# Cross-attention and MX feed-forward on eight cores: the last pair in free banks, dense parts of the maxima, the weight clip on GpSimd, and a new order

## The chip, the cores and the metric

The kernel runs on all 8 cores of one Trainium2 chip. Each core computes 8 of 64 batches and holds all weights itself; nothing is exchanged between cores. The metric is the device time of the slowest core in microseconds (us), as the median of several executions.

The engines of a core are named as in the profile: PE is TensorE (matmuls and transposes; PEld is its weight load), DVE is VectorE, ACT is ScalarE, POOL is GpSimd, and SP is the queue that issues DMA transfers.

## The reference

What is computed, per core for 8 batches of 64 channels by 256 positions:

```
x  = x + attention(layernorm(x), ctx)        # 8 heads of 8 channels, rope on half of each head, softmax
x  = x + feed_forward(layernorm(x))          # over 256 positions, 1024 inner units

attention:    q = rope(Wq x + bq), k = rope(Wk ctx + bk), v = Wv ctx + bv
              out = Wo softmax(q k / sqrt(8)) v + bo
feed_forward: gate = q_act(x) q_w(w_gate)^T,  up = q_act(x) q_w(w_up)^T
              out  = q_act(silu(gate) * up) q_w(w_down)^T

q_act, q_w:   blocks of 32 along the last axis; scale = 2^(floor(log2(block maximum)) - 2);
              each element / scale is rounded to a tiny float and clipped (7.5 for q_act, 6.0 for q_w),
              then multiplied by scale again
```

The weights are quantised on the chip too: there are three of 1024 x 256 values, in six chunks of 128 x 1024.

## The kernel before, in words

Two batches of 64 channels fill the 128 partitions and make a pair; there are four pairs, 0 to 3.

*Attention.* A pair's x is normalised (`ln1_stats`, `ln1_moments`, `ln1_scales` on VectorE, `ln1_rstd`, `normalise_x` on GpSimd). `project_qk` (two halves) and `project_v` run on TensorE, and ScalarE evacuates them. Rope follows: `first_rotation` on VectorE for pair 0, `rope` in three steps on GpSimd for the others. q and k are then cut into three bf16 parts (`high_part`, `middle_part`, `cut_rest`, `cut_low`), and DMA stacks them: straight from SBUF for pair 0 (`load_first_tiles`), through a scratch in DRAM for the others (`parts_out`, `load_stack`). For each batch there are eight `scores` steps, and VectorE takes the negated row maxima (`head_max`) from two banks of PSUM. GpSimd cuts the batch's maxima into three bf16 parts in four small steps (`cut_max`): high, rest, middle, low. They lay in `nm` as the upper halves of f32 numbers, each in place of its own, so that TensorE read every second bf16. `turn_max` transposes them, ScalarE copies them, and a DMA puts them under q's stack as three more rows. Then `scores_t` computes the transposed scores with the maximum already taken off, ScalarE's `exp` reads them from two banks (T_BANK), and `pv` multiplies by v. `turn_out`, `invert_sums`, `divide`, `turn_back` and `project_out` make the attention's output, and `residual` adds x.

*Feed-forward.* A second norm (`ln2_...`), the quantising of x (`x_amax` to `x_quantise`; on GpSimd for pairs 0 to 2, on VectorE for pair 3), `turn_xq`; then for each of two halves of 512 units: `gate_up` into the banks M0 (gate) and M1 (up), `gate` (tanh, ScalarE), `silu` and `inner` (VectorE), the quantising (`inter_amax`, `inter_power`, `inter_inverse`, `inter_round` on VectorE, `inner_scale` and `inner_quantise` on GpSimd, for the halves of VECTOR_INNER on VectorE), `turn_iq` through the bank M2, and `evacuate_iq`. `down` takes both halves in eight matmuls into M2, and `finish` scales the result and adds x; `store_out` writes it.

*Weights.* Each of the six chunks goes through `weight_amax`, `weight_power`, `weight_inverse` (VectorE), `weight_scaled` (GpSimd), `weight_anchor` (ScalarE), the first stage of `weight_round` (a floor under the anchor) and `weight_add` (VectorE), `weight_subtract` (GpSimd), the second stage of `weight_round` (the clip of the rounded weights, VectorE), and `weight_quantised` (GpSimd). TensorE turns two chunks at a time (`turn_weights`) once both are quantised: gate, up, down.

*The order.* A table AT gives each instance of each function a step number. Each engine walks through the steps in turn and issues what is due in one, so that the table alone sets the order on every engine and in SP's queue. Engines wait for each other by semaphores. `take` makes TensorE wait until the last tenant of a bank has been read:

```python
def take(*banks, frees):
    for bank in banks:
        if bank in tenants:
            pe.wait_ge(*tenants[bank])
        tenants[bank] = frees
```

Of the kernel before, what the change touches and what calls it, by code (L numbers as in the profile page):

```python
# [51 lines left out]
NM = ("maximum", "rest", "high", "middle", "low")  # L52

# [55 lines left out]
    "evacuate_qk": (8, 9, 22, 24, 33, 34, 64, 70),
    "first_tiles": (25, 38),  # L110
    "high": (14, 31, 51, 81),
    "middle": (19, 35, 58, 97),
    "evacuate_v": (10, 13, 127, 167),
    "evacuate_max": (47, 63, 91, 113, 135, 158, 189, 205),
    "evacuate_o": (92, 110, 143, 159, 184, 208, 229, 244),
    "evacuate_back": (132, 181, 226, 255),
    "evacuate_xq": (194, 222, 256, 273),
    "gate": (197, 204, 227, 233, 258, 263, 275, 284),
    "evacuate_iq": (235, 243, 266, 270, 285, 286, 294, 296),
# [1211 lines left out]
```

## Time and profile before

| | us |
|---|---|
| three runs | 136.65, 136.79 (median), 137.01 |
| profiled execution | 137.09 |
| its span, slowest core (core 1) | 135.3 |
| spans of all eight cores | 132.3 to 135.3 |

| engine | busy us | share of the span |
|---|---|---|
| TensorE (PE) | 104.1 | 77% |
| VectorE (DVE) | 109.8 | 81% |
| ScalarE (ACT) | 81.3 | 60% |
| GpSimd (POOL) | 94.5 | 70% |

The profile is of one execution. In its timelines a row has the start, the length, the engine, the line of the code, the operation, what it writes and reads, how many instructions are merged in it, and in brackets how long the engine had been idle before it and what ended that. Lengths overlap a little at their ends, since engines are pipelined. Matmul records end where a model of the engine says.

### The profile page before, as it was taken

To read this page: it belongs to the slowest core of one execution; us is meant where nothing else is said; L and a number is where in the kernel's file an instruction comes from. 1 tells how busy PE (TensorE), PEld (TensorE's weight loads), DVE (VectorE), ACT (ScalarE), POOL (GpSimd) and SP (SyncE) were. 2 spreads that over 40 slices of the span, in tenths; PEclk is the share of its full clock that TensorE was granted. 3 is DMA by queue.
4 is the path that set the end of the run, shared out by engine and by line. 5 is a ranking of instruction groups with operands and counts; after the bars stand their busy time and mean duration, and the time that the engine had idled before them with its cause. 6 is when DMAs were issued, how large, how long until landed. Compare 5 with 4: busy or idle time off the path is not lost.

```text
span 135.3 us, 2282 instructions; the slowest of 8 cores (132.3 to 135.3 us)
## 1 busy us (share of the span) xinstructions
PE 104.1 (77%) x704; PEld 54.2 (40%) x704; DVE 109.8 (81%) x227; ACT 81.3 (60%) x154; POOL 94.5 (70%) x111
## 2 busy tenths in 40 slices
PE   0088679423689998999989999899999949495652
PEld 0066546111156334346533575443444523152330
DVE  5706997949897899699999898988969967999921
ACT  4023460940086889989979978889799621514120
POOL 7510379886999989999989885999777795155000
PEclk9999999955555999999999999999999995868655
DMA  4799404779474191348330400000000010001001
GB/s 107 154 322 255 140 7 85 185 220 208 97 246 127 27 202 43 95 126 171 62 113 0 116 8 0 0 8 4 0 2 7 0 39 0 0 0 39 12 32 39
DMA packets 13075, 11.16 MB, mean 82 GB/s; under 512 B 1531, under 2 KB 11387, under 8 KB 13063
## 3 DMA queue, kind: packets, MB, share of 16 engines
q1 hardware_dynamic: 12023, 10.61, 30.1%
q10 hardware_dynamic: 1040, 0.40, 1.5%
q8 instruction: 6, 0.10, 0.3%
q14 instruction: 6, 0.05, 0.1%
HBM read 7.21 MB, written 2.88 MB: 75 GB/s over the span
## 4 chain that ended last, share of the span: by engine, by line
PE 43%; DVE 24%; POOL 9%; issue 8%; ACT 7%; DMA 5%; ACTq 3%; DVEq 0%; POOLq 0%
DVE nm L888 10%; PE ps L610 8%; PE ps L594 8%; PE ps L568 7%; PE ps L582 6%; PE ps L670 5%; DMA k_stack<-parts_sb 5%; PE ps L688 3%; DVE q_stack L1049 3%; ACTq L457 2%; ACT probs L740 2%; ACT iq_t L776 2%; DVE w_am L1025 2%; PE ps L639 2%; POOL y L411 2%
## 5 line engine op out<-in xcount | busy, mean ns | idle before, releaser
L888 DVE TENSOR_REDUCE nm<-ps 128x2 f32<-128x512 f32 x64 | 40.9, 683 | 7.0 <-PE ps L568 6.7
L740 ACT ACTIVATE probs<-ps 128x512 f32<-128x512 f32 x64 | 36.1, 598 | 4.4 <-PE ps L582 2.9
L568 PE MATMUL ps<-k_stack,q_stack 96*128 96x256 bf16 x128 | 25.7, 299 | 7.6 <-DMA k_stack<-parts_sb 4.2
L582 PE MATMUL ps<-q_stack,k_stack 99*128 99x512 bf16 x64 | 22.8, 399 | 0.8 <-ACT probs L740 0.7
L568 PEld LDWEIGHTS ps<-k_stack,q_stack 96*128 96x128 bf16 x128 | 10.0, 103 | 22.4 <-DVE nm L888 7.9
L594 PE MATMUL ps<-probs,v_sb 128*32 128x256 f32 x256 | 18.0, 386 | 0.0
L610 PE MATMUL ps<-xn,w_attn_sb 128*128 128x256 f32 x16 | 8.9, 662 | 9.2 <-POOL xn L1129 9.2
L1217 POOL TENSOR_TENSOR w_r<-w_raw,w_anchor 128x1024 bf16<-128x1024 f32 x6 | 12.8, 2125 | 0.0
L1222 POOL TENSOR_TENSOR w_q<-w_r,w_pow 128x1024 bf16<-128x1024 bf16 x6 | 11.4, 1912 | 0.5 <-DVE w_r L1046 0.5
L1208 POOL TENSOR_TENSOR w_raw<-w_raw,w_inv 128x1024 f32<-128x1024 f32 x6 | 11.6, 1941 | 0.0
L803 ACT CAST parts_sb<-qk 128x768 bf16<-128x768 f32 (+1 forms) x8 | 5.8, 775 | 8.2 <-POOL qk L1159 6.9
L1124 POOL TENSOR_TENSOR rstd<-var,minus_half 128x1 f32<-128x1 f32 x4 | 2.6, 646 | 10.5 <-DVE var L881 10.5
L428 POOL TENSOR_TENSOR y<-inter,inv 128x512 f32<-128x512 f32 x6 | 6.4, 1060 | 4.6 <-DVE inv L976 4.5
L582 PEld LDWEIGHTS ps<-q_stack,k_stack 99*128 99x128 bf16 x64 | 6.1, 100 | 8.4 <-ACT probs L740 5.6
L610 PEld LDWEIGHTS ps<-xn,w_attn_sb 128*128 128x128 f32 x16 | 4.9, 327 | 11.4 <-issue 7.8
L817 ACT ACTIVATE tanh_sb<-ps 128x512 f32<-128x512 f32 x8 | 4.8, 598 | 7.2 <-PE ps L670 7.2
L594 PEld LDWEIGHTS ps<-probs,v_sb 128*32 128x32 f32 x256 | 6.3, 108 | 6.9 <-issue 3.7
L1180 POOL CAST nm<-nm 128x16 bf16<-128x16 f32 x16 | 6.9, 434 | 2.8 <-DVE nm L888 2.1
L610 PE MATMUL ps<-c_in,w_attn_sb 128*128 128x256 f32 x16 | 8.5, 633 | 0.0
L776 ACT COPY iq_t<-ps 128x512 bf16<-128x512 bf16 x8 | 4.7, 585 | 6.2 <-PE ps L679 6.1
L434 POOL TENSOR_TENSOR iq<-r,pow 128x512 bf16<-128x512 fp8e4 x6 | 6.4, 1074 | 2.2 <-DVE r L983 2.2
L688 PE MATMUL ps<-down_t,iq_t 128*128 128x256 bf16 x32 | 6.3, 361 | 1.7 <-ACT iq_t L776 1.5
(98 smaller groups left out, 215.8 us busy)
## 6 DMA issues: line engine op xcount, KB each, us to landing
parts_scratch<-parts_sb SPq DMA_DIRECT2D x12, 192.0 KB, 3.6
q_stack<-parts_scratch SPq DMA_DIRECT2D x12, 96.0 KB
k_stack<-parts_scratch SPq DMA_DIRECT2D x6, 192.0 KB
w_raw<-in_w_gate SPq DMA_DIRECT2D x2, 512.0 KB, 6.9
w_raw<-in_w_up SPq DMA_DIRECT2D x2, 512.0 KB, 6.7
w_raw<-in_w_down SPq DMA_DIRECT2D x2, 512.0 KB, 6.0
x_in<-in_x SPq DMA_DIRECT2D x4, 128.0 KB, 6.2
c_in<-in_ctx SPq DMA_DIRECT2D x4, 128.0 KB, 5.9
```

The costliest lines, as they stand in the source:

```text
L568: mm = nc.tensor.matmul(ps[:, S_BANK + hh, qt * T:(qt + 1) * T], q_stack[0:STACK_ROWS, slot, hh, tile, qt * P:(qt + 1) * P], k_stack[0:STA ...
L582: nc.tensor.matmul(ps[:, T_BANK + kt, :], k_stack[0:SHIFT_ROWS, slot, tile, kt * P:(kt + 1) * P], q_stack[0:SHIFT_ROWS, slot, :, tile, :], ...
L594: mm = nc.tensor.matmul(ps[32 * j:32 * j + 32, O_BANK, g * T:(g + 1) * T], v_sb[:, p % 2, kt, 8 * b + 4 * g + j, :], probs[:, quad % 2, j ...
L610: nc.tensor.matmul(ps[:, M0 + i // 2, (i % 2) * T:(i % 2 + 1) * T], w_qk[:, i, :], src, start=True, stop=True).then_inc(s_qkp, 1)
L688: mm = nc.tensor.matmul(m2_half, iq_t[:, i // 4, (i % 4) * P:(i % 4 + 1) * P], down_t[:, i, :], start=(i == 0), stop=(i == 7))
L740: nc.scalar.activation(probs[:, (n // 4) % 2, (n // 2) % 2, n % 2, :], ps[:, T_BANK + n % 2, :], ACT.Exp, scale=HD ** -0.5).then_inc(s_exp, 1)
L776: nc.scalar.copy(iq_t[:, n, :], m2_bf[:, 0:HALF]).then_inc(s_iqe, 1)
L888: nc.vector.tensor_reduce(nm[:, b, NM.index("maximum"), at:at + NQ], ps[:, S_BANK + n % 2, :].rearrange("p (q k) -> p q k", q=NQ), AX.X, A ...
L1180: return nc.gpsimd.tensor_copy(nm_as_bf16(b, to), nm[:, b, NM.index(name), :])
L1208: nc.gpsimd.tensor_tensor(blocks(chunk(w_raw, c)), blocks(chunk(w_raw, c)), spread(chunk(w_inv, c, SCALES), SCALES), ALU.mult).then_inc(s_ ...
L1217: nc.gpsimd.tensor_tensor(w_r[:, c % 2, :], chunk(w_raw, c), w_anchor[:, c % 2, :], ALU.subtract).then_inc(s_wr, 1)
L1222: nc.gpsimd.tensor_tensor(blocks(chunk(w_q, c)), blocks(w_r[:, c % 2, :]), spread(chunk(w_pow, c, SCALES), SCALES), ALU.mult).then_inc(s_w ...
```

## The change

1. `VECTOR_INNER` keeps only the last half of pair 3: the first half of that pair is scaled and quantised on GpSimd.
2. For that last half, gate and up go to the two T banks, which are free once all exponentials are done; its turned values go to the second S bank, free once all maxima are taken.
3. The last pair's `down` goes to the first S bank, in two parts of four matmuls (`down_last`), each due by itself and waiting for the evacuation of its own half.
4. The three parts of the maxima lie densely in a bf16 tile of their own (`nm_parts`), the rest in `nm_rest`.
5. The clip of the rounded weights is a GpSimd instruction (`weight_clip`).
6. Both norms: variance plus epsilon is computed on GpSimd, and the mean is subtracted from the moments directly, so that the step that negated it is gone.
7. The table AT is new throughout, and with it the order on all engines and in SP's queue.

```diff
-    "load_weights": (3, 8, 29, 30, 48),
-    "load_inputs": (4, 5, 6, 7),
+    "load_weights": (6, 7, 8, 9, 48),
+    "load_inputs": (3, 4, 5, 46),
...
-VECTOR_INNER = (2 * PAIRS - 2, 2 * PAIRS - 1)
+VECTOR_INNER = (2 * PAIRS - 1,)
...
-        nm = sb("nm", [P, 2, len(NM), NQ * HEADS])
+        nm = sb("nm", [P, 2, NQ * HEADS])
+        nm_rest = sb("nm_rest", [P, 2, NQ * HEADS])
+        nm_parts = sb("nm_parts", [P, 2, PARTS, NQ * HEADS], BF16)
...
+        def inner_bank(p, n, m):
+            return T_BANK + m if (p, n) == (LAST, 1) else M0 + m
+        def iq_turned(p, n):
+            return ps[:, S_BANK + 1, :].bitcast(BF16) if (p, n) == (LAST, 1) else m2_bf
+        def down_out(p):
+            return ps[:, S_BANK, 0:T] if p == LAST else m2_half
...
+                if (p, n) == (LAST, 1):
+                    pe.wait_ge(s_exp, 8 * BATCHES)
+                else:
+                    take(M0 + m, frees=(s_int if m else s_hg, 2 * p + n + 1))
...
+            def down_last(n):
+                pe.wait_ge(s_iqe, 2 * LAST + n + 1)
+                if n == 0:
+                    pe.wait_ge(s_max, 8 * BATCHES)
+                for i in range(4 * n, 4 * n + 4):
+                    mm = nc.tensor.matmul(down_out(LAST), iq_t[:, n, (i % 4) * P:(i % 4 + 1) * P], down_t[:, i, :],
+                                          start=(i == 0), stop=(i == 7), skip_group_check=True)
+                if n == 1:
+                    mm.then_inc(s_dn, 1)
...
-                nc.vector.tensor_scalar(minus_mean1[:, p, :], mv1[:, p, 0:1], -1.0, None, ALU.mult)
-                nc.vector.tensor_scalar(var1[:, p, :], mv1[:, p, 1:2], EPS, None, ALU.add).then_inc(s_var1, 1)
...
+            def ln1_var(p):
+                pool.wait_ge(s_mv1, p + 1)
+                nc.gpsimd.tensor_scalar(var1[:, p, :], mv1[:, p, 1:2], EPS, None, ALU.add).then_inc(s_var1, 1)
...
-                    dve.wait_ge(s_wr, c + 1)
-                    nc.vector.tensor_scalar(r, r, W_CLIP, -W_CLIP, ALU.min, ALU.max).then_inc(s_wclip, 1)
...
+            def weight_clip(c):
+                pool.wait_ge(s_wr, c + 1)
+                r = w_r[:, c % 2, :]
+                nc.gpsimd.tensor_scalar(r, r, W_CLIP, -W_CLIP, ALU.min, ALU.max).then_inc(s_wclip, 1)
```

What the new table does is seen at three places. First GpSimd around the first cut of maxima (`nm`, 16 elements wide). Before:

```order
L1208 TENSOR_TENSOR w_raw<-w_raw,w_inv 128x1024
L1171 TENSOR_TENSOR parts_sb<-qk_rest,parts_sb 128x2x256
L1124 TENSOR_TENSOR rstd<-var,minus_half 128x1
L1180 CAST nm<-nm 128x16
L1129 TENSOR_SCALAR xn<-x_in,minus_mean,rstd 128x256
L1184 TENSOR_TENSOR nm<-nm 128x16
L1180 CAST nm<-nm 128x16
L1184 TENSOR_TENSOR nm<-nm 128x16
L1148 TENSOR_TENSOR qk_cos<-qk_raw,tables_sb 128x512
L1152 TENSOR_TENSOR qk_sin<-qk_rot,tables_sb 128x512
L1159 TENSOR_TENSOR qk<-qk_cos,qk_sin 128x512
```

The same place now:

```order
L1172 TENSOR_TENSOR qk_cos<-qk_raw,tables_sb 128x512
L1190 TENSOR_TENSOR qk_rest<-qk,parts_sb 128x512
L1176 TENSOR_TENSOR qk_sin<-qk_rot,tables_sb 128x512
L1140 TENSOR_SCALAR var<-mv 128x1
L1195 TENSOR_TENSOR parts_sb<-qk_rest,parts_sb 128x2x256
L1183 TENSOR_TENSOR qk<-qk_cos,qk_sin 128x512
L1144 TENSOR_TENSOR rstd<-var,minus_half 128x1
L1206 CAST nm_parts<-nm 128x16
L1209 TENSOR_TENSOR nm_rest<-nm,nm_parts 128x16
L1212 CAST nm_parts<-nm_rest 128x16
L1215 TENSOR_TENSOR nm_parts<-nm_rest,nm_parts 128x16
L1149 TENSOR_SCALAR xn<-x_in,mv,rstd 128x256
```

The rotation of pair 2 (cos, sin, sum) has moved ahead of the cut, and the normalised x behind it.

Second, TensorE in the last two pairs, from the gate of pair 3's first half on (L670 and L685 are gate and up, L688, L717 and L706 are down, L679 and L697 turn the quantised half; the semaphores waited for stand in brackets). Before:

```order
L670 MATMUL ps<-gate_t,xq_t 128x512 [waits silu_done,xq_evacuated]
...
L670 MATMUL ps<-up_t,xq_t 128x512 [waits inter_ready]
...
L688 MATMUL ps<-down_t,iq_t 128x256 [waits xq_evacuated,iq_evacuated]
L688 MATMUL ps<-down_t,iq_t 128x256 x7
L670 MATMUL ps<-gate_t,xq_t 128x512 [waits silu_done]
...
L670 MATMUL ps<-up_t,xq_t 128x512 [waits inter_ready]
...
L679 MATMUL ps<-ident,iq 128x128 [waits out_ready,inter_quantised]
```

Now:

```order
L685 MATMUL ps<-gate_t,xq_t 128x512 [waits silu_done,xq_evacuated]
...
L685 MATMUL ps<-up_t,xq_t 128x512 [waits inter_ready]
...
L685 MATMUL ps<-gate_t,xq_t 128x512 [waits exp_done]
...
L717 MATMUL ps<-down_t,iq_t 128x256 [waits xq_evacuated,iq_evacuated]
L717 MATMUL ps<-down_t,iq_t 128x256 x7
L685 MATMUL ps<-up_t,xq_t 128x512 [waits exp_done]
...
L697 MATMUL ps<-ident,iq 128x128 [waits out_ready,inter_quantised]
```

The gate of the last half has moved ahead of pair 1's down and waits for the exponentials alone; its up still stands behind that down.

Third, the end of VectorE's program (hg is silu, inter the product, am2, pow2 and inv2 the block scales, y2 the scaling, r2 the rounding, iq the quantising, out_sb `finish`). Before:

```order
L953 SCALAR_TENSOR_TENSOR hg<-tanh_sb,ps 128x512
L428 TENSOR_TENSOR y2<-inter,inv2 128x512
L960 TENSOR_TENSOR inter<-hg,ps 128x512
L983 TENSOR_SCALAR r2<-y2 128x512
L964 TENSOR_REDUCE am2<-inter 128x16
L971 TENSOR_SCALAR pow2<-am2 128x16
L434 TENSOR_TENSOR iq<-r2,pow2 128x512
L976 TENSOR_SCALAR inv2<-pow2 128x16
L990 SCALAR_TENSOR_TENSOR out_sb<-ps,x2 128x256
L428 TENSOR_TENSOR y2<-inter,inv2 128x512
L983 TENSOR_SCALAR r2<-y2 128x512
L434 TENSOR_TENSOR iq<-r2,pow2 128x512
```

Now:

```order
L975 SCALAR_TENSOR_TENSOR hg<-tanh_sb,ps 128x512
L999 TENSOR_SCALAR inv2<-pow2 128x16
L982 TENSOR_TENSOR inter<-hg,ps 128x512
L987 TENSOR_REDUCE am2<-inter 128x16
L994 TENSOR_SCALAR pow2<-am2 128x16
L999 TENSOR_SCALAR inv2<-pow2 128x16
L439 TENSOR_TENSOR y2<-inter,inv2 128x512
L1006 TENSOR_SCALAR r2<-y2 128x512 x2
L1013 SCALAR_TENSOR_TENSOR out_sb<-ps,x2 128x256
L445 TENSOR_TENSOR iq<-r2,pow2 128x512
```

The scaling and the quantising of the half before the last are gone from VectorE, and pair 2's `finish` has moved from ahead of the last scaling to between the last rounding and the last quantising.

## Rows read from the trace of the kernel before

**Rows 1.** Windows: busy us (instructions) of each engine, clock, DMA share, GB/s

```profile
core 1: us, PE busy (x) PEld busy (x) DVE busy (x) ACT busy (x) POOL busy (x), PEclk, DMA share, GB/s
31.60:102.12 70.52, 65.44 (x513) 32.08 (x514) 63.39 (x122) 56.99 (x109) 63.25 (x70) 0.91 0.30 76
117.59:129.32 11.73, 7.51 (x38) 3.86 (x38) 11.36 (x27) 3.35 (x7) 4.14 (x4) 0.71 0.06 22
```

**Rows 2.** Timeline of TensorE, 10 to 34 us: start, length, engine, line

```profile
10.82 1.06 PE L619 MATMUL ps<-w_attn_sb,c_in 128*128 128x128 f32 x4
...
22.90 0.91 PE L568 MATMUL ps<-k_stack,q_stack 96*128 96x256 bf16 x4
...
29.59 1.03 PE L568 MATMUL ps<-k_stack,q_stack 96*128 96x256 bf16 x4 [3.04 <-DMA k_stack<-parts_sb]
31.83 1.03 PE L568 MATMUL ps<-k_stack,q_stack 96*128 96x256 bf16 x4 [1.20 <-DMA k_stack<-parts_sb]
```

**Rows 3.** Timeline of all engines around the first cut of maxima

```profile
31.60 0.33 POOL L1180 CAST nm<-nm 128x16 bf16<-128x16 f32 x1 [1.75 <-DVE nm L888]
31.78 1.21 DVE L1025 TENSOR_REDUCE w_am<-w_raw 128x32 f32<-128x1024 f32 x1
...
32.70 0.20 POOL L1180 CAST nm<-nm 128x16 bf16<-128x16 f32 x1
32.91 1.22 DVE L405 TENSOR_TENSOR w_raw<-w_raw,w_anchor 128x1024 f32<-128x1024 f32 x1
32.98 1.22 POOL L1184 TENSOR_TENSOR nm<-nm 128x16 bf16<-128x16 f32 x1
...
34.16 1.09 POOL L1148 TENSOR_TENSOR qk_cos<-qk_raw,tables_sb 128x512 f32<-128x512 f32 x1
34.30 0.27 PE L629 MATMUL ps<-ident,nm 128*48 128x128 bf16 x1 [1.44 <-issue]
...
36.43 1.26 POOL L1159 TENSOR_TENSOR qk<-qk_cos,qk_sin 128x512 f32<-128x512 f32 x1
```

**Rows 4.** Groups by line and shape: count | busy us, mean ns | idle before

```profile
L888 DVE TENSOR_REDUCE nm<-ps 128x2 f32<-128x512 f32 x64 | 40.9, 683 | 7.0 <-PE ps L568 6.7
...
L1217 POOL TENSOR_TENSOR w_r<-w_raw,w_anchor 128x1024 bf16<-128x1024 f32 x6 | 12.8, 2125 | 0.0
...
L1046 DVE TENSOR_SCALAR w_r<-w_r 128x1024 bf16<-128x1024 bf16 x6 | 3.3, 554 | 0.0
...
L1129 POOL TENSOR_SCALAR xn<-x_in,minus_mean,rstd 128x256 f32<-128x256 f32 x4 | 2.2, 552 | 0.4 <-PE ps L610 0.2
...
L1225 POOL MEMSET ones<- 128x1024 bf16 x1 | 1.0, 951 | 0.3 <-POOLq L1318 0.3
...
L880 DVE TENSOR_SCALAR minus_mean<-mv 128x1 f32<-128x1 f32 x4 | 0.6, 148 | 0.1
...
L1232 POOL CAST ident<-ident_f 128x128 bf16<-128x128 f32 x1 | 0.3, 289 | 0.1
```

**Rows 5.** Timeline of all engines, 100 to 104 us

```profile
100.21 1.91 POOL L1222 TENSOR_TENSOR w_q<-w_r,w_pow 128x1024 bf16<-128x1024 bf16 x1
...
103.15 0.61 PE L700 MATMUL ps<-ident,w_q 128*128 128x128 bf16 x8
```

**Rows 6.** Timeline of VectorE at 97 us

```profile
97.75 1.03 DVE L1046 TENSOR_SCALAR w_r<-w_r 128x1024 bf16<-128x1024 bf16 x1
```

**Rows 7.** Timeline of all engines, 117 to 133 us: the last pairs

```profile
119.86 1.92 PE L688 MATMUL ps<-down_t,iq_t 128*128 128x256 bf16 x8
...
123.90 0.89 DVE L428 TENSOR_TENSOR y<-inter,inv 128x512 f32<-128x512 f32 x1
124.30 0.40 PE L679 MATMUL ps<-ident,iq 128*128 128x128 bf16 x4 [1.01 <-POOL iq L434]
...
126.44 0.69 DVE L434 TENSOR_TENSOR iq<-r,pow 128x512 bf16<-128x512 fp8e4 x1
...
130.75 1.86 PE L688 MATMUL ps<-down_t,iq_t 128*128 128x256 bf16 x8 [0.77 <-ACT iq_t L776]
```

More of the change, by code:

```diff
@@ L50 @@
 SLOTS = 4
-NM = ("maximum", "rest", "high", "middle", "low")
 BLOCK = 32
@@ new lines @@
+    "project_v": (23, 26, 128, 158),
+    "turn_max": (46, 66, 88, 115, 139, 155, 180, 206),
+    "turn_out": (123, 163, 214, 241),
+    "turn_back": (135, 172, 218, 250),
+    "project_out": (143, 182, 222, 251),
+    "turn_xq": (185, 211, 253, 265),
+    "gate_up": (190, 193, 204, 205, 219, 225, 228, 232, 254, 257, 261, 266, 269, 270, 273, 277),
+    "turn_iq": (226, 236, 256, 259, 280, 282, 290, 291),
+    "down": (246, 274, 284, 292, 293),
+    "turn_weights": (101, 119, 168, 175, 230, 239),
@@ L104 @@
     "exp": (
[3 rows of a table removed]
-    ),
[L109 to L119, printed above, removed]
@@ L120 @@
-    "evacuate_weights": (107, 121, 175, 186, 239, 245),
[3 rows of a table added]
+    ),
+    "evacuate_qk": (9, 10, 22, 24, 31, 35, 57, 60),
+    "first_tiles": (26, 38),
+    "high": (19, 32, 48, 78),
+    "middle": (23, 37, 53, 97),
+    "evacuate_v": (25, 36, 133, 164),
+    "evacuate_max": (46, 66, 89, 116, 140, 156, 181, 207),
+    "evacuate_o": (85, 117, 144, 160, 185, 202, 222, 239),
+    "evacuate_back": (137, 173, 219, 250),
+    "evacuate_xq": (188, 215, 253, 266),
+    "gate": (195, 208, 220, 232, 256, 263, 270, 275),
@@ new lines @@
+    "ln2_moments": (160, 186, 235, 254),
+    "ln2_var": (166, 189, 236, 254),
+    "x_amax": (172, 199, 238, 257),
+    "x_scaled": (178, 204, 241, 261),
+    "x_round": (179, 205, 243, 263),
+    "x_quantise": (180, 206, 250, 264),
+    "silu": (200, 209, 221, 234, 258, 267, 274, 280),
+    "inner": (202, 211, 226, 236, 262, 269, 275, 282),
+    "inter_amax": (204, 213, 237, 241, 265, 270, 276, 283),
+    "inner_scale": (215, 228, 247, 249, 269, 273, 282, 286),
+    "inter_round": (219, 232, 250, 251, 273, 277, 287, 288),
@@ new lines @@
+    "inner_quantise": (220, 233, 251, 257, 275, 279, 288, 290),
+    "finish": (249, 279, 289, 293),
+    "w_add": (43, 55, 110, 126, 164, 175),
+    "w_round": (42, 49, 53, 81, 99, 136, 119, 140, 145, 199, 171, 213),
+    "w_anchor": (33, 47, 92, 112, 131, 157),
+    "normalise_x": (3, 15, 22, 46),
+    "rest": (34, 51, 91),
+    "low": (38, 59, 100),
+    "normalise_x2": (170, 198, 238, 256),
+    "w_scaled": (24, 31, 85, 106, 114, 148),
+    "w_subtract": (47, 69, 120, 130, 182, 190),
+    "w_quant": (53, 94, 153, 159, 208, 222),
@@ L728, in _ @@
                 for p in due(step, "down"):
-                    down(p)
+                    if p < LAST:
+                        down(p)
+                    else:
+                        down_last(p - LAST)
                 for i in due(step, "turn_weights"):
@@ L1058, in _ @@
                     ln1_moments(p)
-                for p in due(step, "ln1_scales"):
-                    ln1_scales(p)
                 for p in due(step, "invert"):
@@ L1070, in _ @@
                     ln2_moments(p)
-                for p in due(step, "ln2_scales"):
-                    ln2_scales(p)
                 for p in due(step, "x_amax"):
@@ L1172, in cut_low @@
                                         ALU.subtract).then_inc(s_low[p], 1)
-            def nm_as_bf16(b, name):
-                return nm[:, b, NM.index(name), :].bitcast(BF16)[:, 1::2]
-            def nm_round(b, name, to):
-                return nc.gpsimd.tensor_copy(nm_as_bf16(b, to), nm[:, b, NM.index(name), :])
-            def nm_subtract(b, first, second, to):
-                return nc.gpsimd.tensor_tensor(to, nm[:, b, NM.index(first), :], nm[:, b, NM.index(second), :],
-                                               ALU.subtract)
             def cut_max(p, b, stage):
                 n = 2 * p + b
+                maximum, rest = nm[:, b, :], nm_rest[:, b, :]
+                high, middle, low = (nm_parts[:, b, r, :] for r in range(PARTS))
                 if stage == 0:
@@ L1271, in _ @@
                     weight_subtract(c)
+                for i in due(step, "w_round"):
+                    if i % 2 == 1:
+                        weight_clip(i // 2)
                 for c in due(step, "w_quant"):
```

173 lines of the change are left out of this document (71 added, 102 removed), and 24 rows, old and new, of the table AT.

## The prediction

> **What bounds the kernel now.** I read three views of the trace, in this order: the busy time by stretch, the timeline at the places where one engine holds up the next, and the groups of instructions by shape for the prices.
>
> The stretches [rows 1] show two regimes. From 31.60 to 102.12 us everything is nearly full: TensorE is busy for 65.44 of 70.52 us, VectorE for 63.39 and GpSimd for 63.25. TensorE has the attention there in a fixed order, so that at most its idle 5 us could be won. GpSimd is idle for 7.27 us. From 117.59 to 129.32 us VectorE alone is full, 11.36 of 11.73 us, while GpSimd is busy for 4.14. After that TensorE and ScalarE finish one pair with nothing beside them.
>
> The timeline at the start of the attention [rows 2] shows TensorE waiting 3.04 and 1.20 us for a k stack in the DMA queue. Then comes the turn of the first maxima at 34.30 [rows 3]. It follows GpSimd, which cuts these maxima into three parts from 31.60 to 34.20, after 1.75 us of waiting for VectorE's last maximum.
>
> **The change part by part.** Three places matter: the first cut of maxima, the weights on GpSimd, and the last pair.
>
> First cut of maxima. Two weight loads, w_up's second half and w_down's first, are issued ahead of the first stacks instead of between them, so that the waits of 3.04 and 1.20 us for the k stacks should go. What is late next? First, the value projection of two pairs moves behind the second q/k projection, where TensorE has no gap; before, it ran from 10.82 in two bursts, the first of 1.06 us [rows 2], in a wait for the normalised x. Two such bursts put the first scores 1.4 to 2.0 us later than 22.90. With 0.65 us for each of eight maxima (683 ns is the mean, [rows 4]) and 1.13 us for a weight maximum among them (31.78 to the next start at 32.91, [rows 3]), the eighth maximum comes at 31.3 to 32.0, against 31.5 before. Second, GpSimd does three rotation steps (34.16 to 37.69, 3.5 us, [rows 3]) ahead of the cut instead of behind it. It had 1.75 us free there, so it reaches the cut at 33.3 at the latest, and at some 32.6 if earlier waits are filled too. With 1.2 us for the cut itself, and up to 1.0 more if VectorE's addition of w_raw and w_anchor falls on it, the turn of the maxima starts at 33.9 to 35.4. I take 34.4, against 34.30. So the stall on DMA goes and GpSimd's chain takes its place: 0.1 lost at this point, between -0.4 and +1.1. What is gained is that GpSimd then has the 3.5 us of rotation behind it, less the 0.55 of a normalised x that now follows the cut: 2.95 us ahead.
>
> Dense parts of the maxima. A cut step of 16 elements takes 0.20 to 0.33 us unless VectorE's addition covers it [rows 3]. The strided write has no visible share in 0.20, so I book nothing; 0.1 us each for 32 steps is the most, hidden but for the first four.
>
> LayerNorm's small steps. VectorE loses two instructions of 0.15 us per norm (L880, [rows 4]); GpSimd gets one, between the 0.10 that such a step can hardly undercut (half of the smallest cut step) and the 0.33 of the largest. On the chain they cancel: nothing. On GpSimd's load I count 0.2 each, for two of them between the cut and the last weight chunk.
>
> The clip on GpSimd. VectorE loses six instructions of 0.55 us [rows 4], 3.3 us of a full engine. GpSimd gets six of 1024 elements, which the trace doesn't show there. From below: filling 1024 elements takes 0.95 us. From above: the subtraction of 1024 with two inputs takes 2.12. The nearest row is the scaling of x, also one input and two operations, 0.55 us for 256 elements [rows 4]. How much of that is per element? The cast of 128 elements takes 0.29 and one of 16 takes 0.20 [rows 3, 4], 0.8 ns an element; at that rate 0.34 of the 0.55 is fixed and a clip takes 0.34 + 0.82 = 1.16; if only 0.20 is fixed, 1.6. I take 1.2, six times 7.2 us. The Trainium skill speaks against the move: in GPSIMD Engine Reference, § 4.1 Engine selection, elementwise work belongs on VectorE, though work with one input is said to run near line rate on GpSimd. As an estimate from that page's 1.03 cycles at 1.2 GHz (§ 3.1), 1024 elements are 0.88 us and a start; by it the six would be about 6.5 us and the slip below nothing.
>
> Is there room for them? The last chunk of w_q ended at 102.12 and TensorE turned it at 103.15 [rows 5], 1.0 us later. It would now end at 102.12 + 0.1 + 7.2 + 0.4 - 2.95 = 106.9, less what GpSimd recovers of its 7.27 idle us. It must recover 3.7 of them to be in time. I hold that for just possible, since it waited for VectorE, which has 3.3 us less to do. I book a slip of 0.3 us, between -0.8 (VectorE's relief lets TensorE make up some of its idle time) and the first rival below.
>
> There is a second price. A cut step took 1.22 us at 32.98 while VectorE added w_anchor from 32.91 [rows 3], and one clip took VectorE 1.03 us at 97.75 [rows 6] against the mean of 0.55. So the two engines hold each other up. The Trainium skill has this as an exclusive lock on a port pair (SBUF — State Buffer, § Who interferes with whom); the first of these rows agrees. The clip is gone from VectorE, but the floor of w_anchor and the addition stay and meet a fuller GpSimd: at worst the 0.48 us that the clip of 97.75 lost, twelve times, 5.8 us, against the 3.3 freed. I book nothing, since VectorE's additions took 1.2 us beside a GpSimd that was nearly full already.
>
> The last pair. Of VectorE's 27 instructions between 117.59 and 129.32, the scaling and quantising of the first half of pair 3 (0.89 and 0.69; to the next start 0.81 and 0.60, [rows 7]) go to GpSimd, which is idle for 7.6 of these 11.73 us [rows 1]: -1.4. Down 3, 1.86 us at 130.75 [rows 7], stood behind the last evacuation; its first half now runs beside that: -0.9. The gate of the last half has its own bank and stands ahead of down 1; but its up still stands behind down 1 (1.92 us at 119.86), and so do the turns of pair 2, the second of which ran at 124.30. Down 2 then ends some 0.6 later, and out 2, which stood ahead of the last scaling on VectorE, now stands right ahead of the last quantising: +0.6. The output projection of pair 3 no longer waits for the turn of xq 2, but VectorE then waits for GpSimd's norm with nothing in between, and the next gate waits for the same silu as before: nothing. Sum: -1.4 - 0.9 + 0.6 = -1.7, between -2.6 and -0.3.
>
> Together: 0.1 + 0.3 - 1.7 = -1.3. The profiled execution took 137.09 us around its span of 135.3, 0.30 above the median 136.79 of the three runs. That gives 135.8 for a profiled execution and **135.5 for the median**.
>
> **The rivals.** *GpSimd becomes the bound* (slower). If a clip takes 2.12, the six are 12.7 us, and the last w_q ends at 112.4 less what is recovered. With 5 of the 7.27 it is 107.4: TensorE waits 4.2 us at the turn of w_down, and the last pairs stand behind it. 136.79 + 0.1 + 4.2 - 1.7 = 139.4. With a clip of 1.6 it is 104.3, 1.1 late: 136.3. It decides from 1.8 us a clip, or from 1.2 with less than 2 us recovered. For it: GpSimd had 63.25 of 70.52 us full already. Against it: one input, and the cast's 0.8 ns an element.
>
> *A new wait takes the last pair's gain* (no change). Out 2 ahead of the last quantising waits for down 2, which waits for GpSimd's iq of pair 2, and GpSimd now has pair 3 as well. If this chain slips by another 1.3 us, 136.8 remains. For it: the turn at 124.30 had waited 1.01 for GpSimd. Against it: GpSimd's 7.6 idle us.
>
> *VectorE was the bound of the middle* (faster). Then its 3.3 us less come through up to some 2 of TensorE's 5 idle us: 133.5.
>
> *The code doesn't get its early loads to bear*: the stacks are late all the same; then the cut is late too, by up to 1 us, and 136.5 remains.
>
> **How the numbers follow.** Forecast 0.50, 134.2 to 136.3. VectorE bound 0.10, below that. No change, from either of its causes, 0.16, 136.4 to 137.2. GpSimd bound 0.24, 137.2 to 139.4. So faster by over 0.3% (0.41 us, about what a measurement can tell here) 0.60, same 0.16, slower 0.24. The range leaves out a tenth at each end: 133.9 to 138.3.
>
> **What would show it.** Right: the clip's group on GpSimd at 1.0 to 1.4 us; the waits on DMA k_stack gone, with the first turn of maxima at 34 to 35; the last w_q by 103; from the end of the last quantising to the last out 2.4 us instead of 3.3. Wrong: a clip over 1.8; TensorE waiting at the turns of weights; VectorE waiting over 1 us ahead of out 2; a first turn of maxima after 35.5.

## The result: slower by 5%, and the profile after

| | us |
|---|---|
| changed kernel, four runs | 143.24 to 145.66, median 144.28 |
| kernel before, on the same chip | 136.64 to 137.01, median 136.72 |
| ratio | 1.052, 95% interval 1.044 to 1.061 |
| profiled execution; its span (core 1) | 143.60; 141.8 |

Executions at a lower granted clock take longer (one kernel below took 154.13 us with its cores at 0.64 to 0.72, and 138.75 to 140.18 with them at 0.86 to 0.90), so ratios leave them out. The forecast was 135.5, with a range up to 138.3. I compare traces by milestones, the times at which the same event comes in the two timelines:

| us from the start of the span | before | after | lag |
|---|---|---|---|
| first normalised x ends | 7.17 | 7.96 | 0.8 |
| second projection starts | 14.78 | 16.11 | 1.3 |
| first scores | 22.90 | 24.00 | 1.1 |
| first turn of the maxima | 34.30 | 36.50 | 2.2 |
| first turn of weights | 58.53 | 60.98 | 2.5 |
| last w_q ends | 102.12 | 107.72 | 5.6 |
| residual of pair 3 | 112.25 | 118.13 | 5.9 |
| last out starts | 132.66 | 139.18 | 6.5 |

So 0.8 us are lost by the first normalised x, 2.2 by the first cut of the maxima, and 3.4 more until the last w_q; the last pair, which was to win 1.7, loses 0.6. The first 0.8 are nearly all one instruction. Before and after (timelines):

```profile
6.62 0.55 POOL L1129 TENSOR_SCALAR xn<-x_in,minus_mean,rstd 128x256 f32<-128x256 f32 x1
```

```profile
6.72 1.24 POOL L1149 TENSOR_SCALAR xn<-x_in,mv,rstd 128x256 f32<-128x256 f32 x1
```

The groups of the changed kernel by line and shape (count | busy us, mean ns | idle before) show what grew:

```profile
L1234 POOL TENSOR_SCALAR w_r<-w_r 128x1024 bf16<-128x1024 bf16 x6 | 6.2, 1040 | 0.2
L1149 POOL TENSOR_SCALAR xn<-x_in,mv,rstd 128x256 f32<-128x256 f32 x4 | 5.3, 1325 | 0.4 <-POOL rstd L1144 0.2
L1163 POOL TENSOR_SCALAR xn<-x,mv,rstd 128x256 f32<-128x256 f32 x4 | 5.1, 1286 | 0.7 <-POOL rstd L1158 0.4 <-PE ps L697 0.2
L1140 POOL TENSOR_SCALAR var<-mv 128x1 f32<-128x1 f32 x4 | 1.2, 295 | 7.3 <-DVE mv L908 7.3
...
L416 DVE TENSOR_TENSOR w_raw<-w_raw,w_anchor 128x1024 f32<-128x1024 f32 x6 | 8.4, 1408 | 0.0
L1065 DVE TENSOR_SCALAR w_anchor<-w_anchor 128x1024 bf16<-128x1024 bf16 x6 | 4.2, 703 | 0.0
L1006 DVE TENSOR_SCALAR r<-y 128x512 fp8e4<-128x512 f32 x8 | 4.5, 577 | 0.6 <-POOL y L439 0.6
```

The clip takes 1.04 us, 0.16 less than I took. But the scaling of the normalised x, 552 ns in [rows 4], takes 1325 and 1286, though it moves the same 256 elements: only its operation and one operand had changed. And three groups of VectorE that nobody touched are longer, as the same groups of the kernel before show:

```profile
L405 DVE TENSOR_TENSOR w_raw<-w_raw,w_anchor 128x1024 f32<-128x1024 f32 x6 | 7.3, 1220 | 0.1
L983 DVE TENSOR_SCALAR r<-y 128x512 fp8e4<-128x512 f32 x8 | 3.8, 470 | 0.2 <-POOL y L428 0.2
L1043 DVE TENSOR_SCALAR w_anchor<-w_anchor 128x1024 bf16<-128x1024 bf16 x6 | 2.8, 472 | 0.0
```

These three alone are 3.2 us more on VectorE (8.4 + 4.2 + 4.5 against 7.3 + 2.8 + 3.8), as much as the 3.3 that the clip freed there.

The window from the first cut of the maxima to the end of the last w_q answers to the first of [rows 1] (columns as there):

```profile
35.36:107.72 72.36, 64.81 (x507) 31.65 (x508) 60.07 (x107) 56.46 (x108) 66.04 (x76) 0.91 0.31 76
```

GpSimd is idle for 6.3 us of the first stretch where it was idle for 7.3, with more to do, so the stretch is longer. VectorE, with 3.3 us of clip gone, is idle for 12.3 us instead of 7.1: what it was relieved of turned into waiting.

The first cut of the maxima (timeline of all engines) answers to [rows 3]:

```profile
31.07 0.40 POOL L1140 TENSOR_SCALAR var<-mv 128x1 f32<-128x1 f32 x1
31.42 1.23 DVE L416 TENSOR_TENSOR w_raw<-w_raw,w_anchor 128x1024 f32<-128x1024 f32 x1
31.44 2.21 POOL L1195 TENSOR_TENSOR parts_sb<-qk_rest,parts_sb 128x512 bf16<-128x512 f32 x1
...
33.62 1.25 POOL L1183 TENSOR_TENSOR qk<-qk_cos,qk_sin 128x512 f32<-128x512 f32 x1
34.83 0.56 POOL L1144 TENSOR_TENSOR rstd<-var,minus_half 128x1 f32<-128x1 f32 x1
35.36 0.19 POOL L1206 CAST nm_parts<-nm 128x16 bf16<-128x16 f32 x1
...
36.50 0.27 PE L639 MATMUL ps<-ident,nm_parts 128*48 128x128 bf16 x1 [5.08 <-issue]
```

The long waits for the first k stacks are gone, as forecast. But GpSimd comes to the cut without a gap at 35.36, while TensorE waits 5.08 us.

The last pair (timeline) answers to [rows 7]:

```profile
120.44 1.23 POOL L1163 TENSOR_SCALAR xn<-x,mv,rstd 128x256 f32<-128x256 f32 x1 [0.18 <-PE ps L697]
121.71 0.42 DVE L952 TENSOR_REDUCE am<-xn 128x8 f32<-128x256 f32 x1 [2.42 <-POOL xn L1163]
...
133.64 0.69 DVE L439 TENSOR_TENSOR y<-inter,inv 128x512 f32<-128x512 f32 x1
134.25 0.75 DVE L1006 TENSOR_SCALAR r<-y 128x512 fp8e4<-128x512 f32 x2
134.75 1.16 POOL L445 TENSOR_TENSOR iq<-r,pow 128x512 bf16<-128x512 fp8e4 x1 [1.78 <-DVE r L1006]
...
135.38 1.08 DVE L445 TENSOR_TENSOR iq<-r,pow 128x512 bf16<-128x512 fp8e4 x1
135.96 1.16 PE L697 MATMUL ps<-ident,iq 128*128 128x128 bf16 x8 [0.96 <-POOL iq L445]
137.25 1.89 PE L706 MATMUL ps<-down_t,iq_t 128*128 128x256 bf16 x8
139.18 0.42 DVE L1013 SCALAR_TENSOR_TENSOR out_sb<-ps,x 128x256 f32<-128x256 f32 x1 [2.72 <-PE ps L706]
```

VectorE stands still for 2.42 us for the norm. At the end both halves of iq become ready within 0.6 us, both are turned in one piece (x8), and the two parts of down run back to back (x8, 1.89 us) as the whole did before; yet from the end of the last quantising to the last out it is 2.72 us instead of 3.34.

From the residual of pair 3 to the end of the last quantising, before and after (columns as in [rows 1]):

```profile
112.25:129.32 17.07, 11.49 (x54) 5.28 (x52) 16.38 (x41) 5.58 (x10) 5.44 (x7) 0.70 0.04 15
```

```profile
118.13:136.46 18.33, 11.20 (x56) 5.12 (x56) 15.36 (x38) 5.27 (x10) 10.47 (x11) 0.75 0.03 10
```

VectorE is nearly full in both. It is busy for 1.0 us less after the change and idle for 2.3 more (0.69, then 2.97), and the wait for the norm alone is 2.42.

### The profile page after: what moved, and what is told of

The parts are those of the page before. It is cut to its first block, busy times and chain, and to the rows that moved or that the text cites. A ratio compares the mean times of both kernels' runs of the same rounds, so it can differ in the third digit from the quotient of the medians.

```text
span 141.8 us, 2272 instructions; the slowest of 8 cores (140.2 to 141.8 us)
## 1 busy us (share of the span) xinstructions
PE 101.8 (72%) x704; PEld 52.0 (37%) x704; DVE 108.9 (77%) x203; ACT 81.1 (57%) x154; POOL 109.7 (77%) x126
## 4 chain that ended last, share of the span: by engine, by line
POOL 22%; PE 22%; DVE 21%; issue 13%; ACT 6%; DMA 6%; ACTq 3%; SPq 2%; POOLq 1%; DVEq 0%
DVE nm L915 8%; PE ps L621 5%; PE ps L579 5%; PE ps L605 4%; DMA k_stack<-parts_scratch 3%; DMA parts_scratch<-parts_sb 3%; PE ps L593 3%; POOL w_r L1228 3%; DVE q_stack L1068 2%; ACTq L468 2%; POOL iq L445 2%; POOL xn L1163 2%; POOL xn L1149 2%; POOL y L439 2%; DVE w_raw L416 2%
## 5 line engine op out<-in xcount | busy, mean ns | idle before, releaser
L915 DVE TENSOR_REDUCE nm<-ps 128x2 f32<-128x512 f32 x64 | 41.5, 683 | 9.7 <-PE ps L579 9.3
L621 PE MATMUL ps<-xn,w_attn_sb 128*128 128x256 f32 x16 | 7.8, 589 | 12.6 <-POOL xn L1149 12.6
L439 POOL TENSOR_TENSOR y<-inter,inv 128x512 f32<-128x512 f32 x7 | 7.4, 1064 | 5.0 <-DVE inv L999 4.9
L818 ACT ACTIVATE qk_raw<-ps,tables_sb 128x256 f32<-128x256 f32 x8 | 3.4, 475 | 13.4 <-PE ps L621 8.7
L445 POOL TENSOR_TENSOR iq<-r,pow 128x512 bf16<-128x512 fp8e4 x7 | 7.6, 1086 | 3.4 <-DVE r L1006 3.4
L621 PEld LDWEIGHTS ps<-xn,w_attn_sb 128*128 128x128 f32 x16 | 4.4, 295 | 14.0 <-issue 8.3
L416 DVE TENSOR_TENSOR w_raw<-w_raw,w_anchor 128x1024 f32<-128x1024 f32 x6 | 8.4, 1408 | 0.0
L621 PE MATMUL ps<-c_in,w_attn_sb 128*128 128x256 f32 x16 | 7.3, 556 | 0.0
L1048 DVE TENSOR_REDUCE w_am<-w_raw 128x32 f32<-128x1024 f32 x6 | 7.2, 1199 | 0.0
```

The lines of the kernel that those rows point to most:

```text
L416: ops.tensor_tensor(y, y, w_anchor[:, c % 2, :], ALU.add).then_inc(done, 1)
L439: ops.tensor_tensor(blocks(y2[:, n, :]), blocks(inter[:, n, :]), spread(inv2[:, n, :], 16), ALU.mult).then_inc(done, 1)
L445: ops.tensor_tensor(blocks(iq[:, n, :]), blocks(r2[:, n, :]), spread(pow2[:, n, :], 16), ALU.mult).then_inc(done, 1)
L621: nc.tensor.matmul(ps[:, M0 + i // 2, (i % 2) * T:(i % 2 + 1) * T], w_qk[:, i, :], src, start=True, stop=True).then_inc(s_qkp, 1)
L915: nc.vector.tensor_reduce(nm[:, b, at:at + NQ], ps[:, S_BANK + n % 2, :].rearrange("p (q k) -> p q k", q=NQ), AX.X, ALU.max, negate=True). ...
```

## The experiments

Theories: **N**, the norm's scaling; **L**/**G**, GpSimd's load sets the pace; **O**, the new order; **T**, the last pair's timing. The kernel before was run beside each of them, with medians of 136.5 to 136.8.

### What the norm costs

*The new order with the old norm:* VectorE makes the negated mean and the variance again, GpSimd adds and multiplies.

> The changed kernel in its new order, with the LayerNorm alone as it was: VectorE makes the negated mean and the variance plus eps at the steps where GpSimd made the variance, and GpSimd scales x by add and multiply. Theory N (the scaling by subtract and multiply takes 1.3 us instead of 0.55 and stands on the chain, at the start, before each pair's attention and before each pair's quantising): the scaling is back at 0.55, the first turn of the maxima comes 1.5 us earlier than 36.50, about 35.0, and the time falls by 4 to 6 us, from 144.3 to 138 to 140. Theory L (GpSimd's load is the bound, whatever it consists of): GpSimd loses 6 us of scaling and 2 of variances out of the 16 that it got, the start gains little, and the time falls by half of the 7.5 us of slowdown at most, to 140.5 to 142. Theory O (the new order and the clip cost the time): it falls by under 1.5 us, to 143 or more.

Measured: 140.40 us, 1.029 of before (1.024 to 1.033), so 3.9 less than the change. The time lies between the ranges of N and L. The first turn of the maxima, at 34.78, is 1.7 us earlier, which N forecast and L did not. Half of the loss is this one part.

*Operation or operand?* In one kernel:

```diff
+ nc.gpsimd.tensor_scalar(mv1[:, p, 0:1], mv1[:, p, 0:1], -1.0, None, ALU.mult)     # first norm
- x_in[:, p, :], mv1[:, p, 0:1], rstd1[:, p, :], ALU.subtract, ALU.mult
+ x_in[:, p, :], mv1[:, p, 0:1], rstd1[:, p, :], ALU.add, ALU.mult
+ nc.gpsimd.tensor_scalar(mean2[:, :], mv2[:, 0:1], 1.0, None, ALU.mult)            # second norm
- x2[:, p, :], mv2[:, 0:1], rstd2[:, :], ALU.subtract, ALU.mult
+ x2[:, p, :], mean2[:, :], rstd2[:, :], ALU.subtract, ALU.mult
```

> The changed kernel with its two norms made differently, to measure the scaling by itself. First norm: GpSimd negates the mean in place and scales by add and multiply, its operand still a column of the pair of moments. Second norm: GpSimd copies the mean to a tile of its own and scales by subtract and multiply from there. If the operation is the cause of 1.3 us, the first scaling takes 0.55 and the second 1.3. If the operand's place is, the first takes 1.3 and the second 0.55. If both are needed, both take 0.55. Each norm has one small GpSimd step more, 0.2 to 0.3 us.

Measured, groups by shape:

```profile
L1166 POOL TENSOR_SCALAR xn<-x,mean,rstd 128x256 f32<-128x256 f32 x4 | 5.0, 1257 | 0.7 <-POOL rstd L1161 0.5
...
L1151 POOL TENSOR_SCALAR xn<-x_in,mv,rstd 128x256 f32<-128x256 f32 x4 | 2.8, 695 | 0.4 <-POOL rstd L1146 0.2
```

The subtract is slow from a tile of its own (1257), the add is not slow from the moments. It is the operation. The whole took 147.5 us in one execution, 3.2 more than the change; how the eight added small steps on GpSimd's row cost more than the four cheaper scalings gave back is not shown.

*The whole norm alone, in the old order:*

> The kernel before, in its old order, with the norm alone changed: variance on GpSimd, scaling by subtract and multiply from the moments. Theory N: each of the eight scalings grows by 0.75; on the chain lie the first two of the first norm and some of the second norm's, so the time goes up by 2 to 4.5 us, to 139 to 141. Theory L: 8 us more on a GpSimd with 7.3 us idle in the middle: up by 1 to 2 us at the end of the weights, to 138 to 139, with no shift of the first turn of the maxima beyond 0.75. Theory O: within 0.5 us of the kernel before.

143.77 us, 1.051 (1.049 to 1.054): 7.0 us, beyond what any theory gave it. The first turn of the maxima came at 36.79, 2.5 us late, not by 0.75 as L had it, and the last out 6.2 late.

*The operation alone, in the old order,* with nothing moved:

```diff
- nc.vector.tensor_scalar(minus_mean1[:, p, :], mv1[:, p, 0:1], -1.0, None, ALU.mult)
+ nc.vector.tensor_scalar(minus_mean1[:, p, :], mv1[:, p, 0:1], 1.0, None, ALU.mult)
- x_in[:, p, :], minus_mean1[:, p, :], rstd1[:, p, :], ALU.add, ALU.mult              # the second norm likewise
+ x_in[:, p, :], minus_mean1[:, p, :], rstd1[:, p, :], ALU.subtract, ALU.mult
```

> The kernel before, in its old order and with its variance on VectorE; VectorE writes the mean where it wrote the negated mean, and GpSimd scales x by subtract and multiply instead of add and multiply. So nothing moves, and only the operation of eight instructions differs. Theory N (the subtract is what the change's norm cost): each scaling takes 1.25 to 1.35 us instead of 0.55, 5.9 us in all, and the time goes up by most of the 7.0 us that the whole norm cost in this order: by 5 to 6.5, to 141.7 to 143.2. Rival (the variance on GpSimd, its 0.3 us and its place in GpSimd's row, cost as much): up by 2 to 4, to 138.7 to 140.7.

142.64 us, 1.043 (1.039 to 1.048): 6.0 us from eight instructions in which one operation differs. The groups:

```profile
L1139 POOL TENSOR_SCALAR xn<-x,minus_mean,rstd 128x256 f32<-128x256 f32 x4 | 4.9, 1224 | 0.6 <-POOL rstd L1134 0.5
L1129 POOL TENSOR_SCALAR xn<-x_in,minus_mean,rstd 128x256 f32<-128x256 f32 x4 | 4.9, 1222 | 0.4 <-POOL rstd L1124 0.2
```

8 x 0.67 = 5.4 us more on GpSimd, and the kernel gets longer by all of it and a little more: none of it was hidden. The rest of the norm's part, the variance on GpSimd, is about 7.0 - 6.0 = 1.0.

*The change with the add in place of the subtract,* the variance still on GpSimd:

> The changed kernel with one thing mended: VectorE writes the negated mean, one step of 0.15 us per norm, and GpSimd scales by add and multiply; the variance stays on GpSimd, and so do the clip and the new order. Theory N: the scaling is back at 0.55, eight times 0.75 less on GpSimd, and the time is within 0.8 us of the 140.4 that the whole norm put back gave. Rival (the variance's move costs as much as the operation): 142 to 143.

138.2 and 140.3 us in two executions, too few for a ratio, but no more than the whole old norm gave: N. The first turn of the maxima is at 34.28 here.

### What the clip costs

*The clip alone on GpSimd, in the old order:*

> The kernel before, in its old order, with the clip of the rounded weights alone on GpSimd, at the steps at which VectorE did it. Theory N: the clip is 1.04 us, six of them 6.2, and what VectorE gets free pays for part of it: the time goes up by 0 to 1 us, to 136.7 to 137.7. Theory L: GpSimd's middle is longer by most of 6.2 us less the idle time it recovers, the last chunk of w_q comes after 105, and the time goes up by 2 to 4 us, to 139 to 141. Theory O, in which the clip is part of the cost of the new order: the same as L here.

141.03 us, 1.032 (1.028 to 1.036): 4.2 us, just over L's range. Window from the first cut to the end of the last w_q, and that w_q:

```profile
31.60:105.84 74.24, 66.75 (x522) 32.28 (x522) 66.26 (x118) 58.00 (x110) 68.70 (x76) 0.92 0.28 72
```

```profile
103.93 1.91 POOL L1225 TENSOR_TENSOR w_q<-w_r,w_pow 128x1024 bf16<-128x1024 bf16 x1
...
106.21 0.61 PE L700 MATMUL ps<-ident,w_q 128*128 128x128 bf16 x8
```

GpSimd's six clips are 6.4 us here; it is idle for 5.5 us of the stretch instead of 7.3, so it takes up 1.7, some is gained elsewhere, and w_q ends 3.7 us later than in [rows 5]. VectorE, with 3.3 us of clip less, is busy for 66.3 us instead of 63.4: it won nothing. The three groups of VectorE named above are 17.5 us here (9.1 + 4.6 + 3.8) instead of 13.9; with the norm alone they stay at 13.9. TensorE turns the last w_q without a gap ahead of it, so the time is not lost in a wait at that turn.

*Norm and clip both as before, in the new order:*

> The changed kernel with both its norms and the clip of the rounded weights as before (VectorE makes the negated mean, the variance and the clip), so that the new order, the dense parts and the last pair are left. Theory G (GpSimd's work sets the pace from the first cut of the maxima to the last chunk of w_q, so that norm and clip cost what they put on it, and the rest of the change costs nothing): the clip is worth about the 4.2 us that it cost alone in the old order, 140.4 less 4.2 = 136.2, within 136 to 137. Theory O (the new order itself costs): 137.5 to 139, with the clip worth less than 3 here. Theory R (the rest of the change gains what was forecast for it, 1.7 at the last pair): 134.5 to 135.5.

1.019 of before (1.015 to 1.023), about 139.3 us: O, just above its range. In the new order the clip is worth 1.1 us by this run and 0.3 by the kernel with an earlier rounding below, not 4.2, and what is left of the change is still 2.6 slower than before.

### The last pair

*The split down alone, in the old order,* with the first S bank for its output:

```diff
- "down": (250, 278, 287, 297),
+ "down": (250, 278, 287, 297, 297),
```

> The kernel before, in its old order, with the last pair's down alone in two halves into a bank of the scores, the first half behind the turn of the second iq; both halves of iq stay on VectorE. Theory T: the first half, 0.93 us, runs beside ScalarE's last evacuation, the last output comes 0.9 us earlier, and the time falls by 0.8 to 0.9 us, to 135.9 to 136.0. Rival (the evacuation ends as late as the first half does, or the second half waits for something else): less than 0.4 us.

135.81 us, 0.992 (0.991 to 0.994): 0.9 less, as forecast. In its timeline the first part of down starts 0.4 us after the last turn, beside ScalarE's evacuation:

```profile
128.74 0.61 PE L685 MATMUL ps<-ident,iq 128*128 128x128 bf16 x4 [1.31 <-DVE iq L440]
...
129.14 1.92 PE L694 MATMUL ps<-down_t,iq_t 128*128 128x256 bf16 x8
129.39 0.59 ACT L796 COPY iq_t<-ps 128x512 bf16<-128x512 bf16 x1 [1.33 <-PE ps L685]
...
131.10 0.42 DVE L1010 SCALAR_TENSOR_TENSOR out_sb<-ps,x 128x256 f32<-128x256 f32 x1 [2.42 <-PE ps L694]
```

*The split, and the half before the last on GpSimd:*

> The kernel before, in its old order, with the last down in two halves, and the scaling and quantising of the first half of pair 3 on GpSimd. My forecast for this move was 1.4 us less than with VectorE, whose row is shorter by 0.81 and 0.60: 134.4. Theory T (the half itself is late: GpSimd takes 1.05 us for each of the two steps where VectorE takes 0.69, with a hand-over before and after each): VectorE gets ahead, but the first half's turn comes later than the second half's needs it, and the time is within 0.5 us of 135.8, or above.

135.77 us, 0.993 (0.991 to 0.996): in the old order the move is worth nothing. Timeline:

```profile
123.49 1.05 POOL L434 TENSOR_TENSOR y<-inter,inv 128x512 f32<-128x512 f32 x1
124.57 0.43 DVE L1003 TENSOR_SCALAR r<-y 128x512 fp8e4<-128x512 f32 x1 [0.77 <-POOL y L434]
125.07 1.05 POOL L440 TENSOR_TENSOR iq<-r,pow 128x512 bf16<-128x512 fp8e4 x1 [0.54 <-DVE r L1003]
125.62 0.53 DVE L991 TENSOR_SCALAR pow<-am 128x16 int32<-128x16 int32 x1
```

Of the 1.41 us that VectorE was spared, it waits 0.77 for GpSimd's scaling, since the rounding between the two steps stayed on VectorE and in its place; 0.36 more go where its pow (0.17 elsewhere) stands beside GpSimd's iq.

*The new order, norm and clip as before, with that rounding two steps earlier:*

> The same kernel, with VectorE's rounding of the first half of pair 3 two steps earlier, ahead of the scaling of its second half. Theory T (the split of the last down gains nothing because this rounding stands behind that scaling on VectorE, so that both halves of iq are turned together): GpSimd's last iq starts 0.7 us earlier, the two turns come apart, and from the second iq's end to the last output it is some 2.5 us instead of 3.5; the time falls by 0.5 to 0.9 us against the kernel without it. Rival (GpSimd and VectorE hold each other up at their two iq, or the evacuations stand in a row): within 0.3 us of it.

140.11 us, 1.023 (1.021 to 1.026), no better than without (1.019). T is out, and it lies further off than the rival's 0.3 us. GpSimd's iq started at 130.40 instead of 130.94 (with only the norm put back), and took 1.43 us instead of 1.16, while VectorE's rounding beside it took 1.15. Both halves were still turned together, and the trace shows what the first waited for:

```profile
132.59 1.12 PE L699 MATMUL ps<-ident,iq 128*128 128x128 bf16 x8 [1.60 <-DVE out_sb L1025]
```

Its turn goes through M2, where pair 2's down lies until `finish` has read it, and that `finish` stands behind the rounding on VectorE.

### The rest, and the sum

*Dense parts alone:*

> The kernel before, in its old order, with the dense parts of the maxima alone (and without GpSimd's first filling of the strided ones). Theory G: GpSimd's steps of the cut get a little shorter, 32 of them, 12.7 us in all before; what they save comes through in part, and the time falls by 0.3 to 1.5 us. Rival (as I forecast: a cut step costs the same dense or strided, and GpSimd does not set the pace): within 0.3 us of the kernel before.

136.67 us, 1.000 (0.998 to 1.002): nothing, as forecast.

*All these parts in the old order:*

> The kernel before, in its old order, with the change's norm, clip and dense parts together and the last down in two halves: the change without its new order, its banks and its moved half. If the parts add up, as theory G has it: 136.7 + 7.0 + 4.2 - 0.9 = 147.0, and the new order then saves 2.7 us of that although it cost 2.3 where norm and clip were left out. If norm and clip take each other's cover (both fill the same idle 7 us of GpSimd) it is more, 148 to 150. If they share one wait, it is 143 to 145, and the order matters little.

147.35 us, 1.079 (1.075 to 1.083). The single parts were 7.0 + 4.2 - 0.9 + 0.0 = 10.3; together they are 10.8. They add up within 0.5, and the new order, with its banks and the moved half, saves 3.1 of it.

*The split down and two early loads, in the old order:*

```diff
- "load_weights": (3, 8, 29, 30, 48),
+ "load_weights": (3, 8, 9, 10, 48),
```

> The kernel before, in its old order, with the last down in two halves and the loads of w_up's second half and w_down's first half ahead of the first stacks. If TensorE's waits of 3.04 and 1.20 us for the k stacks set the start of the attention, they go, the eighth maximum and the first cut come 1 us earlier or more, and the time falls by 0.5 to 1.5 us from 135.8. If GpSimd's row is next in turn, as I forecast for the first cut: within 0.4 us of 135.8, with the first turn of the maxima at most 0.4 us earlier than 34.3.

**134.48 us, 0.985 (0.981 to 0.988): faster than both kernels.** The waits of [rows 2] are gone, and the cut of the maxima, with nothing put ahead of it, follows:

```profile
29.01 1.12 PE L574 MATMUL ps<-k_stack,q_stack 96*128 96x256 bf16 x4 [1.74 <-DVE nm L908]
32.52 0.27 PE L635 MATMUL ps<-ident,nm 128*48 128x128 bf16 x1 [2.40 <-issue]
```

The turn comes at 32.52; with the split alone it came at 33.98.

*Why is the new order slow without norm and clip?* I read the run with the earlier rounding. It is 0.9 us late at the first turn of the maxima (35.18) and 3.3 at the end of the last w_q (105.38); its last pair, from the residual to the last out, takes 20.5 us, as before. With the clip on GpSimd and only the norm as before the last w_q ends at 105.30, no later. The windows from the first cut to that end, without the clip on GpSimd and with it:

```profile
34.03:105.38 71.35, 64.55 (x506) 31.27 (x507) 63.01 (x119) 55.91 (x107) 58.55 (x68) 0.92 0.29 75
```

```profile
32.88:105.30 72.42, 64.95 (x507) 32.10 (x508) 62.05 (x114) 56.30 (x107) 64.23 (x74) 0.89 0.31 77
```

GpSimd is idle for 12.8 us in the first and 8.2 in the second, against 7.3 before. So in this order it is not short of time, and its idle time covers the clip. In the first it waits 5.4 us for VectorE's maxima, against 2.1 in the same stretch before, and VectorE waits 5.0 us for TensorE's scores, against 3.9. VectorE's steps are stretched further:

```profile
L1077 DVE TENSOR_SCALAR w_anchor<-w_anchor 128x1024 bf16<-128x1024 bf16 x6 | 5.0, 827 | 0.0
L1065 DVE TENSOR_SCALAR w_pow<-w_am 128x32 int32<-128x32 int32 x6 | 4.4, 755 | 0.0
```

I tried the weights' rows of the table by themselves, from both sides.

> The changed kernel with norm and clip as before, and with the nine rows of the table that place the weights' steps on VectorE, ScalarE and GpSimd taken from the kernel before. Theory W (the new places of the weights' steps are what the new order costs, since VectorE's short steps there stand beside GpSimd's long ones and wait for them): 135.5 to 137.5, against the 139.3 with the new rows, and VectorE's floor of w_anchor, w_pow and w_inv come back from 0.83, 0.73 and 0.40 us towards 0.47, 0.40 and 0.30. Theory P (the rest of the order, on TensorE above all, is what costs): 138.5 to 140.5.

> The other side: the kernel before with the last down in two halves and the early loads (134.5), and with the weights' rows, TensorE's turns and ScalarE's evacuations of them included, taken from the change. Theory W: 137 to 139, with the same three groups of VectorE longer. Theory P: 134 to 135.5.

147.94 us (1.082, 1.076 to 1.088) and 155.50 (1.137, 1.132 to 1.143): far outside either theory. Rows cut from one order and set into another made waits of their own (in the second VectorE waits 12.3 us for TensorE's scores, and 3.7 without those rows), so these runs tell nothing apart. What the new order costs there stays open; that the stretched steps cause it is argued, not shown.

## Why the prediction was wrong, point by point

- **LayerNorm's small steps: the step that failed, with half of the loss.** "On the chain they cancel: nothing." I priced the steps that were moved, 0.10 to 0.33 us, and not the one whose operation had changed, though I had its row [rows 4] in hand for the clip. The small steps were about right (0.30 and 0.23). The scaling grew from 0.55 to 1.3, eight times, first at 6.72 us with nothing beside it on VectorE. Alone that costs 6.0 us, in the change 3.9 with the rest of the norm.
- **The room on GpSimd: the second step that failed.** I let GpSimd be 2.95 us ahead after the first cut, added 7.2 for the clips, and booked a slip of 0.3. With the old norm the last w_q of the new order ends at 105.3 instead of by 103, with the clip on GpSimd or without it. So the 2.95 did not come out at the end, and the clip is not what makes it late: GpSimd spends the time waiting, 12.8 us without the clip. Why the maxima come late to it there stays open, and with it the 2.6 us that are left of the loss, since they have arisen by that point.
- **The clip itself:** its price was right, 1.04 against 1.2. Alone, in the old order, it cost 4.2 us: of the 7.27 idle us, of which I thought 3.7 to be recoverable, it took up 1.7. That is the rival "GpSimd becomes the bound", near the second of its thresholds (a clip of 1.2 with less than 2 us recovered). That the rival also says 4.2 is luck: it worked that out from a clip of 2.12 and a wait of TensorE at the turn of w_down, and no such wait is there. In the new order the clip costs 0.3 to 1.1.
- **Port contention: "I book nothing" was wrong.** Three groups of VectorE are 3.2 us longer after the change. The clip alone makes them 3.6 longer, and the new order with the clip on VectorE 4.5 (8.2 + 5.0 + 5.2 against 13.9). The stretch at 31.42 above shows both sides: GpSimd's L1195 takes 2.21 us, where the same step took 1.15 on average before, while VectorE adds w_anchor. The Trainium skill has this as an exclusive lock on the port pair of VectorE and GpSimd (SBUF — State Buffer, § Who interferes with whom); the trace agrees. What the longer steps cost in time is not shown.
- **First cut of the maxima:** forecast 34.4, measured 36.50. With the add put back it is 34.28, with the whole old norm 34.78: the working held but for the scaling. Its bound of 1.0 us for a step under VectorE's addition was used up (2.21 - 1.15). What I had not seen is that the early loads alone give 1.5 us at this point if nothing is moved ahead of the cut.
- **Last pair:** forecast -1.7; from the residual of pair 3 to the last out it is 139.18 - 118.13 = 21.1 us against 132.66 - 112.25 = 20.4. Three of the four terms were off by 0.3 to 0.6: VectorE's busy time fell by 1.0 where I took 1.4 for the moved half, the split gave 0.6 behind the last quantising where I took 0.9, and the 0.6 for out 2 did not come, since VectorE has no gap ahead of it. The term that failed is the fourth: "VectorE then waits for GpSimd's norm with nothing in between", booked as nothing, was 2.42 us, and 1.40 with the old norm. In the old order the moved half gave nothing, for another reason: I counted VectorE's two steps and not the rounding between them, which then waits for GpSimd.
- **Dense parts:** nothing, right.
- **VectorE as the bound of the middle:** in the change its busy time there fell by 3.3 us (63.39 to 60.07) and the stretch grew, so it was not the bound there. The clip alone cannot decide it for the old order, since VectorE was not relieved.

## What to carry to other kernels

Where a diff rewrites an instruction to save a neighbour, price the rewritten one again, operation by operation: the add of a negated mean cost less than half as much as the subtract of the mean. An engine's idle time in a stretch does not say what it can take on: with 7.3 us idle GpSimd passed on 3.7 of 6.4 us to the end of its row in one order, and with 12.8 us idle in another order the same clips cost the kernel 0.3 to 1.1. And a step handed to an idle engine gains only if the first engine then has nothing new to wait for: in one order a rounding waited, in the other a norm.
